# Bias matmuls with block-diagonal weights, on queries that GpSimd has put in order

**Profile.** The page is one execution under the profiler, slowest core; times in us unless marked ns, Lnnn a source line. Parts: engine busy times, 40 slices in busy tenths (PEclk is TensorE's granted clock), DMA queues, the critical chain, the costliest instruction groups (busy, mean ns, idle before and its releaser), DMA issues.

```text
span 853.4 us, 26029 instructions
## 1 busy us (share of the span) xinstructions
PE 776.7 (91%) x10367; PEld 544.6 (64%) x10367; DVE 582.9 (68%) x1640; ACT 374.3 (44%) x731; POOL 261.2 (31%) x258
## 2 busy tenths in 40 slices
PE   5689899999998988999999998988899799999996
PEld 4477565666655554566656564555576589998986
DVE  7486786666687897888979897986565723333315
ACT  3664112222226522465564562747666344444430
POOL 2590000000066640001211211114677434444540
PEclk9796899999997985789969798988999989999999
DMA  7710033336601884224423423222231447877838
GB/s 213 276 51 1 1 113 105 109 108 207 208 0 32 258 257 126 66 32 124 114 35 110 104 53 108 52 58 71 59 97 54 155 140 233 260 224 241 244 113 271
DMA packets 106752, 108.48 MB, mean 127 GB/s; under 512 B 48540, under 2 KB 92524, under 8 KB 105692
## 3 DMA queue, kind: packets, MB, share of 16 engines
q1 hardware_dynamic: 102332, 98.18, 39.5%
q0 software_dynamic: 4320, 8.89, 3.0%
HBM read 82.51 MB, written 44.45 MB: 149 GB/s over the span
## 4 chain that ended last, share of the span: by engine, by line
PE 57%; DVE 18%; DMA 8%; issue 5%; POOL 4%; ACT 4%; SPq 3%; POOLq 0%; DVEq 0%; ACTq 0%
PE bank L2328 6%; DVE sb_arena L1457 6%; PE bank L2338 6%; PE bank L1930 6%; PE bank L1919 6%; PE bank L1931 6%; PE bank L1987 4%; PE bank L2013 3%; PE bank L2068 3%; PE bank L2036 2%; DMA sb_arena<-in_w 2%; ACT sb_arena L1011 2%; PE bank L2248 2%; PE bank L2258 2%; PE bank L2381 1%
## 5 line engine op out<-in xcount | busy, mean ns | idle before, releaser
L1457 DVE TRANSPOSE_TENSOR_REDUCE sb_arena<-bank 128x16 f32<-128x512 f32 x192 | 120.5, 686 | 12.7 <-PE bank L2036 11.3
L1011 ACT ACTIVATE sb_arena<-bank 128x512 f32<-128x512 f32 x192 | 101.8, 627 | 50.3 <-PE bank L2036 50.3
L1102 ACT ACTIVATE sb_arena<-bank,sb_arena 128x256 f32<-128x256 f32 (+1 forms) x160 | 62.2, 448 | 86.0 <-PE bank L2328 85.4
L937 ACT ACTIVATE sb_arena<-bank 128x512 f32<-128x512 f32 x64 | 38.2, 597 | 140.5 <-PE bank L1931 140.5
L842 POOL DMA_INDIRECT expert_results<-sb_arena x71 | 67.9, 957 | 85.4 <-DVE sb_arena L1777 60.1
L1919 PEld LDWEIGHTS bank<-sb_arena 128*128 128x128 f32 x512 | 67.8, 196 | 40.6 <-issue 28.0
L1919 PE MATMUL bank<-sb_arena 128*128 128x128 f32 x512 | 70.4, 281 | 9.0 <-DVE sb_arena L1283 9.0
L1283 DVE TENSOR_TENSOR sb_arena<-sb_arena,bank 128x512 f32<-128x512 f32 x64 | 43.7, 685 | 47.6 <-ACT sb_arena L937 47.5
L2328 PE MATMUL bank<-sb_arena 128*128 128x256 f32 (+1 forms) x320 | 70.9, 365 | 3.4 <-DMA sb_arena<-in_w 2.4
L1347 DVE SCALAR_TENSOR_TENSOR sb_arena<-bank,sb_arena 128x128 f32<-128x128 f32 x256 | 71.6, 343 | 2.1 <-PE bank L1919 2.0
L834 POOL DMA_INDIRECT dispatched_rows<-sb_arena x64 | 63.7, 995 | 22.5 <-issue 17.7
(11 more groups left out here) (286 smaller groups left out, 1359.2 us busy)
## 6 DMA issues: line engine op xcount, KB each, us to landing
sb_arena<-in_w SPq DMA_DIRECT2D x40, 578.0 KB, 4.8
dispatched_rows<-in_padding SPq DMA_DIRECT2D x8, 2064.0 KB, 9.5
sb_arena<-q_parts SPq DMA_DIRECT2D x8, 512.0 KB, 5.7
sb_arena<-k_parts SPq DMA_DIRECT2D x8, 512.0 KB, 6.7
context_rel<-sb_arena SPq DMA_DIRECT2D x256, 8.0 KB
sb_arena<-expert_results SPq DMA_DIRECT2D x16, 256.0 KB, 6.0
sb_arena<-dispatched_rows SPq DMA_DIRECT2D x31, 129.0 KB, 2.3
q_parts<-sb_arena SPq DMA_DIRECT2D x24, 128.0 KB, 3.3
```

Of the source, the lines that this page charges most:

```text
L1011: nc.scalar.activation(dst, src, ACT.Exp).then_inc(s_ex, 1)
L1457: v.tensor_reduce(dst.rearrange("p h b -> p (h b)"), ring(i, 1, r)[:, :].rearrange("p (b c) -> p b c", c=32), AX, ALU.max, apply_transpose ...
```

**Starting point.**

| | before |
|---|---|
| time, median of 3 | 852.73 us (850.19 to 853.98) |
| the profiled execution | 855.23 us, span 853.4 us |
| granted TensorE clock, mean | 0.907 |
| busy: TensorE, VectorE, ScalarE, GpSimd | 776.7, 582.9, 374.3, 261.2 us |
| relative scores on TensorE (line 1987) | 2,048 matmuls, 64.2 us busy, 290.9 to 547.1 us |

**Computes.**

```python
scores = jnp.einsum('bhqd,bhkd->bhqk', q, k)
rel_idx = jnp.clip(pos[None, :] - pos[:, None], -32, 32) + 32
rel = rel_emb[rel_idx]
scores = scores + jnp.einsum('bhqd,qkd->bhqk', q, rel)
scores = jnp.where(causal[None, None], scores, NEG_INF)
attn = jax.nn.softmax(scores, axis=-1)
```

**Change tried.** The four matmuls of one query, each of 32 rows by 32 columns of the array, become one of 128 by 128. Its weights, `windows`, hold 64 shifted blocks in bfloat16: four copies of a 32 by 32 block of the table `GTB` on the diagonal and zeros elsewhere; GpSimd builds them once. GpSimd also copies the queries of each pair into `ordered`, in which the 64 columns of one matmul are neighbours. The result of a query is a run of 64 elements in the bank, where it was every eighth element; VectorE's read access pattern changes with it. Buffers move: the projections' tiles go to where the exponentials are written later, so that ScalarE waits for their stores before its first exponentials. `ordered` shares its place with the shared expert's weights `W1S`, whose load moves from the start of the attention to its last pair, with a semaphore of its own.

```diff
+SL = BX + REL + 1
@@ buffers
+        projections_end = R.at
+        R = Region(RT_end)
+        VT = R.take(QS * TPC * H * VW).rearrange("p (s t n) -> p s t n", s=QS, t=TPC)
         QR = R.take(2 * CH).rearrange("p (s n) -> p s n", s=2)
...
+        windows = arena[:, R.at:R.at + BQ * P // 2].bitcast(BF16).rearrange("p (m x) -> p m x", x=P)
         rows0 = R.take(NT * RW)
+        ordered = arena[:, R.at:R.at + REL * P // 4].bitcast(BF16).rearrange("p (q m) -> p q m", m=P // 2)
         W1S = R.take(W1W)
@@ SyncE
+                else:
+                    sp.wait_ge(s_gen, NP * BG)
+                    sp.dma_start(W1S[:, :], A["w1s"]).then_inc(s_w1s, 16)
...
-                             (woT1[:, :], A["woT1"]), (W1S[:, :], A["w1s"])):
+                             (woT1[:, :], A["woT1"])):
@@ GpSimd
             nc.gpsimd.memset(VT[:, :, :, :], 1.0).then_inc(s_vt, 1)
+            nc.gpsimd.memset(windows[:, :, :], 0.0).then_inc(s_win0, 1)
+            pool.wait_ge(s_win0, 1)
+            pool.wait_ge(s_tb, 1)
+            for a in range(4):
+                rows = GTB[REL * a:REL * a + REL, 0:REL]
+                sliding = bass.AP(rows.tensor, rows.offset, [list(rows.ap[0]), [1, BQ], [1, REL]])
+                nc.gpsimd.tensor_copy(windows[REL * a:REL * a + REL, :, REL * a:REL * a + REL], sliding
+                                      ).then_inc(s_win, 1)
+                pool.wait_ge(s_win, a + 1)
...
+            def order_queries(i, k):
+
+                pool.wait_ge(s_in[k], 16 * (i + 2 - k))
+                if i:
+                    pool.wait_ge(s_gen, i * BG)
+                nc.gpsimd.tensor_copy(ordered[:, :, :], QG[k][:, :, :].rearrange("p g (b q) -> p q (g b)", q=REL)
+                                      ).then_inc(s_ord, 1)
+
             for c in range(NC):
...
+                if c == 3:
+                    order_queries(0, 0)
...
+            order_queries(1, 1)
             pool.wait_ge(s_ex, 1)
...
+                if 1 <= i < NP - 1:
+                    order_queries(i + 1, 1 - i % 2)
                 if i >= 2:
                     context(i - 2)
                     residual1(i - 2)
@@ ScalarE
+            for k in range(QS):
+                act.wait_ge(s_qst[k], 16 * QD * len(range(k, NC, QS)))
             exponentials(0)
@@ VectorE, bias_out
-                    src = bank[5 + g % 2][:, :].rearrange("p (m x) -> p m x", x=8)
+                    src = bank[5 + g % 2][:, :].rearrange("p (x m) -> p m x", x=8)
@@ TensorE, relative_scores
                 if g == 0:
-                    pe.wait_ge(s_in[k], (i + 2 - k) * 16)
+                    pe.wait_ge(s_ord, i + 1)
...
-                out = bank[5 + g % 2][:, :].rearrange("p (g b x) -> p g b x", g=PH, x=8)[:, :, 0:BLK - kind, :]
-                queries = QG[k][:, :, :].rearrange("p g (b q) -> p g b q", q=REL)[:, :, kind:BLK, :]
+                out = bank[5 + g % 2][:, :].rearrange("p (x g b) -> p g b x", g=PH, x=8)[:, :, 0:BLK - kind, :]
+                queries = ordered[:, :, :].rearrange("p q (g b) -> p g b q", g=PH)[:, :, kind:BLK, :]
                 for x in range(8):
                     q = g % 4 * 8 + x
                     first = BX - 32 * kind - q
-                    for a in range(4):
-                        rows = slice(32 * a, 32 * a + 32)
-                        ins = mm(out[rows, :, :, x], GTB[rows, first:first + 32], queries[rows, :, :, q],
-                                 start=True, stop=True, skip_group_check=True)
+                    ins = mm(out[:, :, :, x], windows[:, first, :], queries[:, :, :, q],
+                             start=True, stop=True, skip_group_check=True)
                 ins.then_inc(s_gen, 1)
```

More of the change, by code:

```diff
@@ L186, in build @@
         RT_2 = R.take(2 * CH).rearrange("p (s n) -> p s n", s=2)
+        RT_end = R.at
         assert R.at <= scan_end
@@ L223, in build @@
         LO = R.take(2 * QS * CH, BF16).rearrange("p (s w n) -> p s w n", s=QS, w=2)
-        VT = R.take(QS * TPC * H * VW).rearrange("p (s t n) -> p s t n", s=QS, t=TPC)
+        assert R.at <= early
         R = Region(attn_end)
@@ L243, in build @@
         reach = R.take(E * KT).rearrange("p (e k) -> p e k", e=E)
+        assert R.at >= projections_end
+        windows = arena[:, R.at:R.at + BQ * P // 2].bitcast(BF16).rearrange("p (m x) -> p m x", x=P)
+        assert BQ * P // 2 <= NT * RW
         rows0 = R.take(NT * RW)
+        ordered = arena[:, R.at:R.at + REL * P // 4].bitcast(BF16).rearrange("p (q m) -> p q m", m=P // 2)
+        assert REL * P // 4 <= W1W
         W1S = R.take(W1W)
@@ L363, in build @@
         s_tb = sem("s_tb")
+        s_win0 = sem("s_win0")
+        s_ord = sem("s_ord")
+        s_w1s = sem("s_w1s")
+        s_win = sem("s_win")
         s_in = [sem("s_in0"), sem("s_in1")]
@@ L1059, in shared_hidden @@
                                          bias=W1S[:, 2 * I1 + b:2 * I1 + b + 1]).then_inc(s_sact, 1)
-            act.wait_ge(s_wm[1], 16 * 11)
+            act.wait_ge(s_wm[1], 16 * 10)
             features(2)
@@ L1516, in last_pair @@
                 inverse_deviations(3, 0, 5)
-                dve.wait_ge(s_wm[1], 16 * 11)
+                dve.wait_ge(s_wm[1], 16 * 10)
                 normalise1(0)
@@ L2103, in project @@
             def project(j):
-                pe.wait_ge(s_wm[1], 16 * 11)
+                pe.wait_ge(s_wm[1], 16 * 10)
                 pe.wait_ge(s_cx, j + 1)
@@ L2214, in _ @@
                     pe.wait_ge(s_tab, 16 * 7)
-                    pe.wait_ge(s_tb, 1)
+                    pe.wait_ge(s_win, 4)
                 if c >= 4:
@@ L2240, in shared_up @@
                     pe.wait_ge(s_hT, 3 * NC + 7)
+                    pe.wait_ge(s_w1s, 16)
                 for b in blocks:
```

**Forecast.** The prediction took TensorE to bound the stretch from 330 to 560 us, where seven pairs repeat. Its sum was 852.7 - 13.5 (half the bias matmuls' 27 us on the chain) + 1 = 840 us, range 827 to 853.

**After the run.** New time over old: 1.0107, so slower.

| | before | after |
|---|---|---|
| time, median of 4 | 853.11 us (850.19 to 853.98) | 861.90 us (857.56 to 870.48) |
| ratio, with its 95% interval | | 1.0107 (1.006 to 1.0154) |
| the profiled execution | 855.23 us, span 853.4 us | 858.62 us, span 856.5 us |
| granted TensorE clock, mean over the kernel | 0.907 | 0.885 |

What follows compares the result with a forecast made beforehand.

Steps and rivals of the forecast that it cites:

- 1 us more around them: Outside the pairs: the sum adds 1 us, with the first GpSimd copy, during the projections, costing perhaps 1 or 2 us.
- 60 ns was estimated for a full matmul: Bias matmuls: at most half of a float32 128x128 matmul's 123 ns, so 0.5 us per bank instead of about 1.0.
- row tiles that run one behind the other: Bias matmuls before: 32 fill a bank in about 1.0 us, 32 ns each, so the four row tiles do not overlap.
- Half of 27 us is 13.5 us gained: Pairs, 330 to 560 us: bias matmuls hold 27 of 230 us of TensorE's chain; halving them gains 13.5 us.
- 1 or 2 us: Projections: the first GpSimd copy, waited for in order, may cost this, about what the faster banks give back there.
- half a cycle: Later pairs: GpSimd's copy has half of a pair's cycle of some 33 us to finish in.
- the estimated 2 to 4: GpSimd's copy of the queries: some 2 to 4 us, by its 1,035 ns for 1,024 elements.
- The block weights are built while GpSimd idles: Building the block weights: GpSimd does it in its idle time; the sum gives it no cost.
- The rival named, strided reading that slows VectorE: VectorE's strided reads cost like ScalarE's (723 against 588 ns) or more; with an 8 us first copy, 858 us; slower had 0.09.

**Why the prediction was wrong.**

**What was forecast, and what came.** 840 us was forecast for 852.7, by 13.5 us less in the attention pairs and 1 us more around them. The change made the kernel slower: 861.9 against 853.1 us, ratio 1.0107 (1.006 to 1.0154).

**The main cause.** Two things together. The gain in the pairs did not arrive, because TensorE's granted clock fell where its matmuls were saved; and GpSimd's ordering copy, which the gain was to pay for, stands in front of the bias matmuls and made the kernel slower. For the first: in the stretch of the pairs the clock was 0.83 of full speed before and 0.78 after, TensorE's busy time stayed at 228 us although the bias matmuls took 28 us less, and the stretch took 241.6 us instead of 242.6 in the two profiled executions. Adding work back shows it: in a version without the long copy and the long memset, issuing each block matmul twice raised the clock of the pairs to 0.90, shortened them from 243.0 to 237.3 us, and moved the ratio from 1.0056 (1.0031 to 1.008) to 0.9977 (0.9947 to 1.0006). The Trainium skill, "TensorE: Matmul & The Clock Gate", section "What's actually happening", says that the chip gates TensorE's clock by how busy it has been. The doubling agrees with that: more matmuls, and a higher clock. The profile's busy time alone does not show it, for TensorE was busy for 227.8 us of the pairs at 0.78 and, with the matmuls of the changed kernel doubled, for 215.7 us at 0.90. For the second: with the copy cut into four pieces, each awaited alone, the ratio fell from 1.0147 (1.0115 to 1.0179) to 1.0056, some 7.5 us (861.1 and 853.6 us), and TensorE's waits for the copy from 11.6 us to 3.7.

**The price of the matmuls: the number right, the reason wrong.** 60 ns was estimated for a full matmul, from half of a float32 one with twice the columns; 61 ns came, and 0.5 us for a bank. But the prediction read 32 ns for each small matmul as row tiles that run one behind the other, and so gave the saving to the block weights. The runs do not bear that out: with full matmuls on the unordered queries TensorE took 121 ns for each, 61.8 us in all, nearly the 64.2 us of four times as many small ones. The main cost was the reading of every 32nd element, 64 bytes apart. With small matmuls on ordered queries, and results written side by side, it was 37.9 us. So the new order saved 26 of the 33 us (64.2 - 37.9) and the block weights 6.6 (37.9 - 31.3). Without the ordering the block weights would have saved 2.4 us (64.2 - 61.8): that TensorE's saving on these matmuls came out as large as estimated was luck. How much of the 26 us is due to the layout of the results was not tried with small matmuls; with full ones the reading alone made 30.5 us (61.8 - 31.3). The Trainium skill, "SBUF — State Buffer", section "Door 1: The DMA port swizzle", says that SBUF is read in lines of 16 bytes and an access that crosses to a new line pays; the two prices, 121 and 61 ns, agree with that.

**"Half of 27 us is 13.5 us gained": the step that failed.** Halving the share of a line in the chain takes every other row as fixed. The bias matmuls' share did fall, from 11.8% to 6.3%, but the score matmuls, untouched in code, rose from 10.3% to 14.4%, and over the kernel from 56.0 to 70.5 us for the same 512 (61.8 us where the clock was raised to 0.90 by doubled bias matmuls). With the clock at 0.90, by doubled matmuls and with the copy in pieces, the pairs took 237.3 us, 5.3 us less than in the trace before the change (a profile not taken beside this one), under half of the 13.5. Single matmuls at that clock were not run, so what they would have gained is not known.

**The copy: "1 or 2 us" and "half a cycle" were too little.** It takes 3.66 us, inside the estimated 2 to 4. During the projections TensorE waited 4.9 us for it, and they grew by 3.3 us; without the copy they were 3.8 us shorter again. In the pairs the half cycle was not there: in one pair the load was issued at 393.8 us, landed and let the copy start at 402.2, and the first bias matmul came at 406.4, 0.6 us after the copy's end. TensorE waited 3.8 us in all in the pairs of the changed kernel's trace, 6.5 us in another.

**"The block weights are built while GpSimd idles": wrong, though small in the total.** GpSimd idled; VectorE did not. One memset of 7.07 us held VectorE's SBUF operations until it ended, and the first expert matmul came at 79.4 us instead of 73.6. Moved into the expert loop it held a 64-element copy for 7.02 us, and the kernel took 868.9 us. As eight float32 memsets of 0.52 us, which together ended within 4.01 us, it held nothing that counts (whether the pieces or the shorter total did that was not tried apart), and the first expert matmul came at 73.5 us. The total did not fall with that, however (ratio 1.0147): that run's pairs and tail were longer by 3.2 and 2.4 us. Why is open; 4.1 us of shift before the first projection was all that the hold was worth by then, and the clock of the pairs differs by 0.01.

**The rival named, strided reading that slows VectorE, did not come.** Its copy took 678 ns, 682 before.

**What stays open.** With small matmuls on ordered queries the clock was lowest, 0.74, and the pairs longest, 250.2 us, though as many matmuls were issued as in the kernel before; with full matmuls on unordered queries, as long busy as before, it was 0.76. So neither the number of matmuls nor their busy time alone orders the clocks of these kernels. The waits for GpSimd's copy do not either: with them cut to 3.7 us the clock was still 0.78. That doubling raises it was shown twice; a rule was not found.

**What to carry to other kernels.**

Before a saving on TensorE is booked, look at its granted clock in that stretch: where its mean already lies between its two levels (0.83 here), less work can be paid back by a slower clock, and the test is cheap, issue the saved matmuls twice. Price a small matmul's moving operand by its stride before its shape, and cut a helper's long copy ahead of its consumer into pieces that are awaited one by one. Beside a busy VectorE, write zeros as short memsets.

**What the runs showed of the hardware.**

- A matmul of 56 or 64 columns in bfloat16 took 121 ns with columns 64 bytes apart (clock of the pairs 0.76) and 61 ns with neighbouring ones (0.78), the results side by side in both. Issued twice with the same operands, it took 46 ns each (47.1 us for 1,024, clock 0.90).
- A GpSimd memset costs by elements and not by bytes: 7.07 us for 8,192 in bfloat16, 3.51 us for 4,096 in float32, and 0.52 us for 512.
- GpSimd's copy of 2,048 bfloat16 elements read 64 bytes apart took 3.66 us, 1.79 ns for each; its copy of 1,024 neighbouring float32 elements took 1,036 ns, 1.01 ns for each. In four pieces it is 1.05 us each, 4.2 us together.
